# High and low parts of a short token tile as one set of stationary columns in the second products

**Profiler page.** How to read it: one execution, slowest core, us unless ns; L and a number is a source line. 1 busy time by engine, 2 the same in 40 slices (tenths; PEclk the granted TensorE clock), 3 DMA queues, 4 the chain that set the end, 5 groups by cost and what they waited for, 6 DMA issues and landing times.

```text
span 152.4 us, 2919 instructions
## 1 busy us (share of the span) xinstructions
PE 140.2 (92%) x982; PEld 128.1 (84%) x982; DVE 116.0 (76%) x315; ACT 94.8 (62%) x222; POOL 33.2 (22%) x66
## 2 busy tenths in 40 slices
PE   6999999998779788996889998999999999999991
PEld 1888989788779767995768987999999999999990
DVE  1188997995967549989962879999777778697753
ACT  3007878899476467950139895957949495958500
POOL 7343493676077442003020000000000000000000
PEclk9999999999999999999999999999999999999999
DMA  4999930000000000000000218595160513200012
GB/s 133 409 401 405 397 124 0 0 0 9 0 0 0 0 4 0 0 0 0 2 4 0 38 70 264 159 268 171 47 183 6 127 54 110 71 0 0 4 39 77
DMA packets 6013, 13.62 MB, mean 89 GB/s; under 512 B 664, under 2 KB 1768, under 8 KB 6000
## 3 DMA queue, kind: packets, MB, share of 16 engines
q1 hardware_dynamic: 6000, 13.46, 26.5%
HBM read 13.00 MB, written 0.46 MB: 88 GB/s over the span
## 4 chain that ended last, share of the span: by engine, by line
PE 68%; DVE 9%; ACT 8%; issue 6%; DMA 4%; POOL 2%; SPq 1%; POOLq 1%; DVEq 0%; ACTq 0%
PE bank L1455 15%; PE bank L1456 7%; PE bank L1274 6%; PE bank L1276 5%; PE bank L1275 5%; PE bank L1278 5%; PE bank L1277 5%; PE bank L1234 4%; DMA pt<-in_patches_b 4%; PE bank L1305 3%; ACT hid_h L705 2%; ACT hid L687 2%; PE bank L1246 1%; PE bank L1426 1%; DVE m_l L955 1%
## 5 line engine op out<-in xcount | busy, mean ns | idle before, releaser
L1455 PE MATMUL bank<-e,hid_h 128*128 128x384 f32 (+1 forms) x120 | 34.3, 354 | 0.0
L687 ACT ACTIVATE hid<-bank,w_e 128x256 f32<-128x256 f32 (+1 forms) x48 | 23.9, 504 | 13.8 <-PE bank L1278 12.2
L1456 PE MATMUL bank<-e,hid_l 128*128 128x192 f32 (+1 forms) x120 | 30.1, 251 | 0.0
L1108 DVE TENSOR_TENSOR hid_l<-hid,hid_h 128x256 fp32r<-128x256 f32 (+1 forms) x48 | 21.1, 450 | 2.7 <-ACT hid_h L727 2.5
L1100 DVE TENSOR_TENSOR hid<-hid,pt 128x256 f32<-128x256 f32 (+1 forms) x36 | 16.1, 455 | 8.2 <-ACT hid L687 7.9
L727 ACT CAST hid_h<-hid 128x256 fp32r<-128x256 f32 (+1 forms) x48 | 19.7, 432 | 3.6 <-DVE hid L1100 3.6
L1455 PEld LDWEIGHTS bank<-e,hid_h 128*128 128x128 f32 (+1 forms) x120 | 21.2, 177 | 0.7
L1456 PEld LDWEIGHTS bank<-e,hid_l 128*128 128x128 f32 (+1 forms) x120 | 21.5, 179 | 0.0
L1274 PE MATMUL bank<-xa_h,e_h 128*128 128x256 f32 (+1 forms) x48 | 14.7, 307 | 0.9 <-issue 0.5
L1276 PE MATMUL bank<-xa_h,e_l 128*128 128x256 f32 (+1 forms) x48 | 14.2, 296 | 0.0
L1277 PE MATMUL bank<-xc,e_h 128*128 128x256 f32 (+1 forms) x48 | 14.2, 295 | 0.0
(11 more groups left out here) (226 smaller groups left out, 349.9 us busy)
## 6 DMA issues: line engine op xcount, KB each, us to landing
w_e<-in_first SPq DMA_DIRECT2D x8, 385.5 KB, 4.0
w_e<-in_second SPq DMA_DIRECT2D x8, 288.0 KB, 2.9
pt<-gate_rows SPq DMA_DIRECT2D x6, 288.0 KB, 4.8
pt<-in_patches_a SPq DMA_DIRECT2D x3, 448.0 KB, 4.2
pt<-in_patches_b SPq DMA_DIRECT2D x2, 480.0 KB, 5.8
w_m<-in_mlp SPq DMA_DIRECT2D x1, 768.0 KB, 10.1
w_in<-in_in_x SPq DMA_DIRECT2D x1, 642.0 KB, 7.3
w_m<-in_mlp SPq DMA_DIRECT2D x1, 576.0 KB, 8.6
```

Of the source, the lines that this page charges most:

```text
L687: a.activation(hid[:, chunk, t0:t0 + m], bk[:, 0:m], ACT.Gelu, bias=bias)\
L1108: v.tensor_tensor(hid_l[:, s * HC + c, t0:t0 + m], hid[:, s * HC + c, t0:t0 + m], hid_h[:, s * HC + c, t0:t0 + m].bitcast(F32), ALU.subtract)\
L1455: mm(both, hid_h[:, chunk0 + c, t0:t0 + m], pair, start=start and c == 0, stop=False)
L1456: ins = mm(high, hid_l[:, chunk0 + c, t0:t0 + m], w[:, c, 0, :], start=False, stop=stop and c == chunks - 1)
```

**Old kernel.**

| what | value |
|---|---|
| median of 3 runs | 154.71 us (154.38 to 154.82) |
| profiled execution, its own time | 154.15 us |
| its span | 152.4 us |
| TensorE matmul busy | 140.2 us (92%) |
| TensorE weight load busy | 128.1 us (84%) |
| VectorE busy | 116.0 us (76%) |
| ScalarE busy | 94.8 us (62%) |
| granted TensorE clock | full speed in all 40 slices |
| 94.4 to 102.8 us: TensorE / VectorE busy | 8.40 / 8.34 us |
| 102.8 to 149.4 us: TensorE / VectorE busy | 46.49 / 36.39 us |
| chain of waits, 102.79 us: the five bias products of 384 columns (L1559) | 1.06 us |
| first matmul after the first expert's second products (L1274, 94.37 us) | 0.53 us of issue before it |

**Computes.**

```python
# h: 576 x 192, float32 throughout
mlp = gelu(rmsnorm(res) @ mlp_W1) @ mlp_W2          # 192 -> 768 -> 192
h = h + mlp
x = layernorm(h)
topk_scores, topk_idx = top_k(x @ Wg, 2)
p = softmax(topk_scores)
for e in range(8):                                  # 192 -> 384 -> 192
    y[e] = gelu(x @ W1[e] + b1[e]) @ W2[e] + b2[e]
h = h + sum_over_the_two_chosen(p * y)
```

**Patch.** The high and low parts of the hidden tokens now lie in one buffer. Behind the 576 high columns of a chunk stand first the 64 low columns of the short tile, and then the low columns of the other tiles, so the high and low columns of the short tile are 128 neighbouring columns. `down_last` loads these as one set of stationary columns and multiplies them with the 384 weight columns, once per chunk. Rows 0 to 63 of the bank then hold what came of the high part, rows 64 to 127 what came of the low part (its product with the low weights is computed too, and is not read). The three places where VectorE takes the short tile out of its bank each get an operation more, which adds the first 192 columns of rows 64 to 127. The low part of the short tile is made by a subtraction of its own for all chunks at once (`split_last`), and the second half's subtractions shrink from 320 to 256 columns. The gated activations' low part (`yz_l`) moves to the chunks of the new buffer that are free at that time.

```diff
--- before.py
+++ after.py
@@ -51,6 +51,7 @@
 NT = len(TILES)
 HALF_TILES = [range(0, 2), range(2, NT)]
 HALVES = [(0, 2 * P), (2 * P, T - 2 * P)]
+SHORT = TILES[-1][1]
 
 PER = 3
 GROUP = PER * LENGTH
@@ -206,10 +207,12 @@
         cb = pt_flat[:, 0:EXPERTS * T]
 
         yz2 = w_in[:, :, :].rearrange("p a n -> p (a n)")[:, 0:IC * T].rearrange("p (c t) -> p c t", c=IC)
-        hid_h = sb("hid_h", [P, FC, T], F32R)
-        hid_l = sb("hid_l", [P, FC, T], F32R)
+
+        hid_parts = sb("hid_parts", [P, FC, 2 * T], F32R)
+        hid_h, last_l, hid_l = hid_parts[:, :, 0:T], hid_parts[:, :, T:T + SHORT], hid_parts[:, :, T + SHORT:2 * T]
+        last_both = hid_parts[:, :, T - SHORT:T + SHORT]
         yz_h = hid_h[:, 0:IC, :]
-        yz_l = hid_l[:, 0:IC, :]
+        yz_l = hid_parts[:, IC:2 * IC, 0:T]
 
 
         dtv = sb("dtv", [GROUP, NG])
@@ -286,6 +289,7 @@
         up_done, up_used = sem("up_done"), sem("up_used")
         mlp_hi = sem("mlp_hi")
         scaled, hid_hi, hid_split = sem("scaled"), sem("hid_hi"), sem("hid_split")
+        last_split = sem("last_split")
         mlp_done, h1_half, h1_done = sem("mlp_done"), sem("h1_half"), sem("h1_done")
 
         gate_done, gate_read, score_done = sem("gate_done"), sem("gate_read"), sem("score_done")
@@ -1026,13 +1030,21 @@
                     link(v.tensor_copy(hid_h[:, c, t0:t0 + m], hid[:, c, t0:t0 + m]))
                 else:
                     dve.wait_ge(mlp_hi, c + 1)
+                m = 2 * P
                 v.tensor_tensor(hid_l[:, c, t0:t0 + m], hid[:, c, t0:t0 + m],
                                 hid_h[:, c, t0:t0 + m].bitcast(F32), ALU.subtract).then_inc(hid_split, 1)
+
+            def split_last(chunk0, chunks):
+
+                c = slice(chunk0, chunk0 + chunks)
+                v.tensor_tensor(last_l[:, c, :], hid[:, c, T - SHORT:T], hid_h[:, c, T - SHORT:T].bitcast(F32),
+                                ALU.subtract).then_inc(last_split, 1)
 
             for n in range(MLP_UPS):
                 split_hidden(n)
                 if n == 0:
                     turn_low(3)
+            split_last(0, FC)
 
 
             def second_residual(k):
@@ -1041,6 +1053,8 @@
                 v.tensor_tensor(acc[0:m, k, :], TILE_BANK[k][0:m, 0:D], h0[0:m, k, :], ALU.add)\
                     .then_inc(h1_half, 1)
                 dve.wait_ge(h1_half, k + 1)
+                if k == NT - 1:
+                    link(v.tensor_tensor(acc[0:m, k, :], TILE_BANK[k][m:2 * m, 0:D], acc[0:m, k, :], ALU.add))
                 v.tensor_tensor(acc[0:m, k, :], TILE_BANK[k][0:m, D:2 * D], acc[0:m, k, :], ALU.add)\
                     .then_inc(h1_done, 1)
                 dve.wait_ge(h1_done, k + 1)
@@ -1104,10 +1118,13 @@
 
                 h, c = divmod(j, HC)
                 t0, m = HALVES[h]
+                m = 2 * P
                 dve.wait_ge(hid_hi, before + (j + 1))
                 v.tensor_tensor(hid_l[:, s * HC + c, t0:t0 + m], hid[:, s * HC + c, t0:t0 + m],
                                 hid_h[:, s * HC + c, t0:t0 + m].bitcast(F32), ALU.subtract)\
                     .then_inc(hid_split, 1)
+                if j == UPS - 1:
+                    split_last(s * HC, HC)
 
             expert_low(0, 0, 0)
 
@@ -1163,6 +1180,9 @@
             def combine_rest(k):
                 m = TILES[k][1]
                 dve.wait_ge(y0_half, k + 1)
+                if k == NT - 1:
+                    link(v.scalar_tensor_tensor(acc[0:m, k, :], TILE_BANK[k][m:2 * m, 0:D], cw[0:m, k, 0:1],
+                                                acc[0:m, k, :], ALU.mult, ALU.add))
                 v.scalar_tensor_tensor(acc[0:m, k, :], TILE_BANK[k][0:m, D:2 * D], cw[0:m, k, 0:1],
                                        acc[0:m, k, :], ALU.mult, ALU.add).then_inc(y0_used, 1)
 
@@ -1446,8 +1468,18 @@
             turn(2)
             output(4)
 
+            def down_last(w, chunks, chunk0, start, stop):
+
+                dst = TILE_BANK[NT - 1][0:2 * SHORT, 0:2 * D]
+                for c in range(chunks):
+                    ins = mm(dst, last_both[:, chunk0 + c, :], w[:, c, :, :].rearrange("p a n -> p (a n)"),
+                             start=start and c == 0, stop=stop and c == chunks - 1)
+                return ins
+
             def down(k, w, chunks, chunk0, start, stop):
 
+                if k == NT - 1:
+                    return down_last(w, chunks, chunk0, start, stop)
                 t0, m = TILES[k]
                 both, high = TILE_BANK[k][0:m, 0:2 * D], TILE_BANK[k][0:m, 0:D]
                 for c in range(chunks):
@@ -1476,6 +1508,8 @@
 
                     turn(4)
                 pe.wait_ge(hid_split, FC if k in HALF_TILES[0] else 2 * FC)
+                if k == NT - 1:
+                    pe.wait_ge(last_split, 1)
                 down(k, m2, FC, 0, True, True).then_inc(mlp_done, 1)
 
             def gate(h, bk):
@@ -1532,13 +1566,15 @@
                 for j in range(UPS):
                     up(s, j, before)
 
-            def down_all(s, before, split, start=False, stop=False, done=None):
+            def down_all(s, before, split, lasts, start=False, stop=False, done=None):
 
                 pe.wait_ge(ex_lo, split)
                 for k in range(NT):
                     if k in (0, HALF_TILES[1].start):
 
                         pe.wait_ge(hid_split, before + (MLP_UPS + (HC if k == 0 else UPS)))
+                    if k == NT - 1:
+                        pe.wait_ge(last_split, lasts)
                     if start and done is None:
                         pe.wait_ge(y0_used, k + 1)
                     ins = down(k, e2[s], HC, s * HC, start, stop)
@@ -1547,11 +1583,11 @@
 
 
             pe.wait_ge(cwT_copy, 2)
-            down_all(0, 0, w2_at(0), start=True, stop=True, done=y0_done)
+            down_all(0, 0, w2_at(0), 2, start=True, stop=True, done=y0_done)
 
             pe.wait_ge(scaled, UPS)
             up_all(0, 2 * UPS, w1_at(2))
-            down_all(1, UPS, w2_at(1), start=True)
+            down_all(1, UPS, w2_at(1), 3, start=True)
 
             pe.wait_ge(b2_ready, 1)
             pe.wait_ge(cwT_lo, 1)
@@ -1559,13 +1595,13 @@
                 mm(TILE_BANK[k][0:m, 0:2 * D], cs[:, t0:t0 + m], b2s[:, :, :].rearrange("e a n -> e (a n)"),
                    start=False, stop=False)
             up_all(1, 3 * UPS, w1_at(3))
-            down_all(0, 2 * UPS, w2_at(2))
+            down_all(0, 2 * UPS, w2_at(2), 4)
             with pe.Fori(0, PERIODS // 2 - 1) as i:
                 for s in range(2):
 
                     up_all(s, i * (2 * UPS) + (s + 4) * UPS, i * 4 + (2 * s + 8))
-                    down_all(1 - s, i * (2 * UPS) + (s + 3) * UPS, i * 4 + (2 * s + 9))
-            down_all(1, (EXPERTS - 1) * UPS, w2_at(EXPERTS - 1), stop=True, done=moe_done)
+                    down_all(1 - s, i * (2 * UPS) + (s + 3) * UPS, i * 4 + (2 * s + 9), i * 2 + (s + 5))
+            down_all(1, (EXPERTS - 1) * UPS, w2_at(EXPERTS - 1), EXPERTS + 1, stop=True, done=moe_done)
 
 
 def _position_ids():
```

**Forecast.** TensorE was taken to bound the kernel from the second expert's second products on, VectorE in the MLP and at the end. +0.78 + 0.38 - 1.5 - 0.06 = -0.4 us gave 154.3 us, range 153.6 to 155.0.

**Outcome.** Run time stayed within half a per cent, down by 0.35%.

The changed kernel takes 154.32 us, median of 20 runs (153.58 to 158.5), against 154.77 us for the kernel before (20 runs beside it): ratio 0.9965 (0.9951 to 0.9979). In a second series of runs the medians were 154.12 and 154.44 us, the ratio 0.9977 (0.9963 to 0.9991). So it is faster, by some 0.1 to 0.5%, or a third to half a microsecond. Three of the changed kernel's 20 executions and four of the other's took 157.8 to 159.5 us; they stand in the medians and ranges, while the ratios are estimated over the other executions alone, so that a ratio is not the quotient of two medians.

The account below looks back on a forecast made before the run.

Parts of the forecast that it names:

- the forecast's sum: Whole kernel: +0.78 us in the MLP, +0.38 at the end, -1.5 in six experts, -0.06 in the last: -0.4 us.
- A chunk of the short tile saves 0.085 us: Experts' second products: folding the 192-column step into the 384-column one saves 0.085 us per chunk, three chunks per expert.
- 1.5 + 0.06: Gain in the experts: 1.5 us from the second to seventh (18 x 0.085), some 0.06 us from the last.
- The first expert's share: First expert's saving from its shorter products: lost, because TensorE then waits for VectorE's low part of the next weights.
- the six products gain nothing: MLP's short tile: no gain, since VectorE sets the pace; added subtraction and residual addition cost +0.40 + 0.38 = +0.78 us.
- the added addition costs 0.38 us: Very end, on VectorE: the added operation that folds in the second half of the rows costs 0.38 us.
- the last products' gain: Last expert's saving: nearly lost, VectorE still adding tile 3 when the last product ends; some 0.06 us remain.
- could add a wait: Second expert's stage: VectorE, busy 8.34 of 8.40 us, could add a wait of some tenths; outside the sum.
- A slower 384-column step: Merged steps with full weights at the bias products' 0.21 us: 0.05 us saved per chunk, 0.9 in all, about 154.9 us.

**Why the prediction was right.**

The prediction was 154.3 us from 154.71 (-0.4 us); the change measured 154.32 us beside 154.77 for the kernel before, ratio 0.9965 (0.9951 to 0.9979), and 0.9977 (0.9963 to 0.9991) in a second series. The main cause of so small a gain from 30 products fewer: TensorE sets the pace only from the second expert on, where the merged products win about 1.75 us, and VectorE, on the path between the MLP and the first expert and at the end, gets three operations more on that path (a subtraction that makes the short tile's low part, and two additions that fold in the second half of its rows), which cost 0.40, 0.39 and about 0.4 us. The two halves were timed apart. With the new form in the experts alone the kernel takes 153.17 us (ratio 0.9914, 0.9886 to 0.9941), with it in the MLP alone 155.53 us (1.0058, 1.0036 to 1.0079). What each operation costs is read from single traces; with the added additions left out the kernel takes 153.38 us (0.9933, 0.9909 to 0.9958), too wide an interval to tell one such cost from two.

Traced from GpSimd's root (the inverse square root of a normalization) ahead of the MLP to the last addition, the change gives -0.54 us, where the forecast's sum is -0.40. The times alone cannot confirm that sum to a tenth, since the two series differ by 0.2 us.

Point by point:

- *A chunk of the short tile saves 0.085 us, because the 192-column step goes and the 384-column step gets a little longer with 128 weight columns.* Right in sum, a little low. In the traces three chunks take 0.55 us in place of 0.78, which is 0.077 per chunk and less than forecast; the first step of the next products, which the forecast left out, takes 0.11 in place of 0.14, so it is 0.26 us per expert after all, 0.09 per chunk. Over the six experts the changed trace gains 1.59 us (94.37 to 148.33 before, 95.78 to 148.15 after); the sum had 1.5. From GpSimd's root for the experts' second half of rows to the last addition, the stretch shrank from 73.06 us to 71.30 in the kernel whose added additions were left out, by 1.76; the sum had 1.5 + 0.06. That term was mis-sized by 0.2 us. The weight load's records last some 190 ns for 128 columns and 135 ns for 64. The Trainium skill ("TensorE: Matmul & The Clock Gate", LDWEIGHTS (loading the stationary operand)) states that a load takes time by its columns; these records agree in the direction, but doubling the columns does not double their time.
- *The first expert's share is lost, because TensorE then waits for VectorE's low part of the next weights.* Right. TensorE's gap ahead of its first product behind that expert grew from 0.53 to 0.76 us, just what the three chunks saved; that low part ends 0.10 us before the product in both traces, and from GpSimd's root for the experts' second half of rows to the product both kernels take 17.7 us (76.65 to 94.37, 78.05 to 95.78).
- *In the MLP the six products gain nothing, and the added subtraction and addition cost 0.40 + 0.38 us.* Right: +0.40 and +0.39 in the trace. Six more products put into TensorE's wait there shortened the wait from 1.93 to 0.86 us and left the time where it was (154.03 us beside 154.12). Only where TensorE's clock fell ahead of these products did TensorE come onto the path, as told below.
- *At the end the added addition costs 0.38 us and the last products' gain is nearly lost.* Right: 0.39 us from its start to the next. The last products gave 0.13 us in place of 0.06, for the short tile's first addition starts 0.67 us behind that of the tile before, and not 0.80.
- *VectorE, nearly full in the second expert's stage, could add a wait.* It did not: no new wait of TensorE shows in that stage.
- *A slower 384-column step, at the pace of the five bias products (0.21 us each), would make the kernel slower.* It did not come about: the merged steps start 0.18 us apart, and the bias products' 0.21 us was a poor bound for them.

What was not in the sum is TensorE's clock behind its wait for the normalized rows ahead of the MLP's last products, which the change lengthens from 1.53 to 1.93 us. In the first traced execution of the changed kernel the granted clock fell to half (1.2 GHz) late in the six merged products (1.58 us in place of 1.3), which still ended before VectorE came to them: behind them nine steps of 256 columns ran 0.21 us apart in place of 0.12, and the stretch between GpSimd's two roots for the experts' rows was 0.39 us longer than before the change, no more than the added addition. In the second traced execution, and in that of the kernel with the new form in the MLP alone, the fall came ahead of these products, VectorE waited for them, and the stretch was another 0.43 and 0.63 us longer. It is the likely source of part of the spread, which was not shown. Nothing shows that it sets the median: the changed kernel's clock stayed at 0.996 or more in 3 of the 17 executions behind the first ratio and in 8 of the 12 behind the second, and the second did not come out better (ratio 0.9977 after 0.9965). But no run forced the clock either way. Filling the wait moved the median by 0.09 us, with full clock in 10 of 12 executions, hardly more than the 8 of 12 of the changed kernel beside it. What the fall costs on average, and when the clock falls, stay open.

The changed kernel's trace also runs 0.61 us late ahead of anything that the change costs. It is not the change's: the kernel before with nothing but the new buffer takes 154.70 us beside 154.56 (ratio 1.0004, 0.9989 to 1.0020), and the changed kernel itself reaches that root at 56.09 us in one trace and at 55.53 in the other, beside 55.48 in the kernel before. Compared by their spans alone (152.4 and 152.5 us), the two profiled executions would have said that the change gives nothing.

**What to carry to other kernels.**

Two short stationary tiles that meet the same moving columns can be loaded side by side and stream once; here that saved 0.09 us per chunk, and it paid only in stages where TensorE set the pace, so the new form in the experts with the old one in the MLP (ratio 0.9914) beats the new form in both (0.9965). Price what the fold costs the engine that takes the result: one more dependent addition of 64x192 cost 0.39 or 0.40 us each time it stood on the path. And compare profiled executions from mark to mark, since a start that varies by 0.6 us hides a change of 0.5.

**What the runs showed of the hardware.**

- A pair of products of 384 and 192 columns takes longer with 128 weight columns than with 64: in the kernel before, such pairs start 0.29 us apart on full tiles (70.04, 70.33 and 70.61 us in the MLP) and 0.26 on the short one. The difference lies between the start of the 384-column product and that of the 192-column one (0.20 us against 0.17); from there to the next pair it is 0.09 us in both. Merged steps of 384 columns with 128 weight columns start 0.18 us apart.
- After a wait of 1.93 us TensorE's granted clock fell to the lower of its two levels (1.2 GHz) in three of the four traced executions that had that wait, and in none of the three with 1.53 us. The mean granted clock was under 0.995 in 24 of the 40 executions that the ratios count of kernels with the longer wait, and in none of 57 with the shorter. These kernels differ in more than the wait, so that its length is the cause is not shown. The Trainium skill ("TensorE: Matmul & The Clock Gate", Part 1: The HAM clock gate) states that the gate follows how busy the engine has been; the traces agree so far as the falls came at the end of that wait or behind it.
- Two executions of one kernel lost the clock at different places, 0.4 us and 1.3 us behind the end of the wait, and 0.43 us lay between them in the stretch from root to root.
